# Layer normalisations inside the attention loop: where they are applied, and when probabilities are transposed

**Profile.** How to read it: one execution, slowest core, us unless ns; L and a number is a source line. 1 busy time by engine, 2 the same in 40 slices (tenths; PEclk the granted TensorE clock), 3 DMA queues, 4 the chain that set the end, 5 groups by cost and what they waited for, 6 DMA issues and landing times.

```text
span 475.7 us, 8144 instructions
## 1 busy us (share of the span) xinstructions
PE 396.0 (83%) x2616; PEld 351.4 (74%) x2616; DVE 334.6 (70%) x777; ACT 177.9 (37%) x330; POOL 165.0 (35%) x152
## 2 busy tenths in 40 slices
PE   4998678778796878788478559996799999999994
PEld 4786467758685767777368458984799999998884
DVE  2749778988798787977875897528465555675663
ACT  3363134352353334433333415245244444443320
POOL 2272542344211622325211285700750004430750
PEclk9999679999998999979967659887799999999999
DMA  8910639520101010010600005430344446744341
GB/s 231 316 24 8 107 57 346 173 26 7 20 0 19 8 17 10 2 25 2 183 7 1 0 0 186 146 112 0 135 153 134 149 143 180 223 131 158 108 134 44
DMA packets 63105, 44.33 MB, mean 93 GB/s; under 512 B 30068, under 2 KB 59876, under 8 KB 63076
## 3 DMA queue, kind: packets, MB, share of 16 engines
q1 hardware_dynamic: 60003, 35.55, 26.6%
q0 software_dynamic: 3072, 8.39, 5.6%
HBM read 22.48 MB, written 20.19 MB: 90 GB/s over the span
## 4 chain that ended last, share of the span: by engine, by line
PE 53%; DVE 23%; issue 9%; POOL 7%; ACT 4%; DMA 2%; SPq 1%; DVEq 1%; POOLq 0%
PE psS L292 6%; PE psS L293 6%; PE psS L294 6%; POOL c_prob L481 4%; PE psO L292 4%; PE psO L294 3%; PE psO L293 3%; DVE c_neg_max L1158 3%; DVE c_exp L1166 3%; PE psM L292 3%; PE psM L294 2%; PE psM L293 2%; PE psE L1559 2%; PE psE L292 2%; DVE c_sum L1173 2%
## 5 line engine op out<-in xcount | busy, mean ns | idle before, releaser
L481 POOL TENSOR_TENSOR c_prob<-c_exp,c_inv 128x616 f32<-128x616 f32 x32 | 41.8, 1368 | 126.4 <-DVE c_inv L1175 70.5
L533 POOL DMA_INDIRECT y_back<-ys_dram,slot_i x32 | 31.8, 994 | 75.1 <-DMA ys_dram<-y_rows 58.6
L1559 PE MATMUL psE<-ident,c_prob 128*128 128x128 f32 x160 | 30.0, 308 | 27.9 <-DVE c_probT_lo L864 19.5
L1559 PEld LDWEIGHTS psE<-ident,c_prob 128*128 128x128 f32 x160 | 20.2, 154 | 33.7 <-DVE c_probT_lo L864 25.9
L864 DVE TENSOR_TENSOR c_probT_lo<-psE,c_probT_hi 128x512 fp32r<-128x512 f32 (+1 forms) x48 | 28.6, 596 | 23.0 <-ACT c_probT_hi L563 22.6
L522 POOL DMA_INDIRECT xs_dram<-xn,slot_i x32 | 31.6, 987 | 33.4 <-DVE slot_i L1046 24.4
L563 ACT ACTIVATE c_probT_hi<-psE 128x512 fp32r<-128x512 f32 (+1 forms) x48 | 25.2, 525 | 40.1 <-PE psE L1559 40.1
L630 ACT ACTIVATE c_exp<-c_exp 128x616 f32<-128x616 f32 x32 | 22.6, 716 | 37.3 <-DVE c_exp L1166 37.3
L864 DVE TENSOR_TENSOR hT_lo<-psS,hT_hi 128x512 fp32r<-128x512 f32 x24 | 16.6, 691 | 25.7 <-ACT hT_hi L563 25.7
L292 PE MATMUL psS<-e_w_hi,xsT_lo 128*128 x96 | 29.7, 309 | 3.5 <-DVE xsT_lo L864 3.3
L1166 DVE TENSOR_TENSOR c_exp<-psS,c_neg_max 128x308 f32<-128x308 f32 x64 | 27.6, 473 | 3.4 <-POOL c_prob L481 0.2
(11 more groups left out here) (258 smaller groups left out, 1368.6 us busy)
## 6 DMA issues: line engine op xcount, KB each, us to landing
xs_dram<-xn SPq DMA_DIRECT2D x2, 3072.0 KB, 15.7
xs_rows<-xs_dram SPq DMA_DIRECT2D x24, 256.0 KB, 3.0
ys_dram<-y_rows SPq DMA_DIRECT2D x24, 256.0 KB, 2.2
e_w_lo<-in_L_ffn_ew SPq DMA_DIRECT2D x16, 256.0 KB, 4.8
x<-in_x SPq DMA_DIRECT2D x1, 1536.0 KB, 9.2
s_raw<-in_L_ffn_sw SPq DMA_DIRECT2D x3, 512.0 KB, 9.7
out_x<-x SPq DMA_DIRECT2D x3, 512.0 KB, 3.5
vb<-v_dram SPq DMA_DIRECT2D x64, 20.0 KB, 2.2
```

The source lines that it names most:

```text
L481: g.tensor_tensor(c_prob[:, f, 0:KEYS, :].rearrange("p k h -> p h k"), c_exp[:, f, :, :], rep(c_inv[:, f, :], 2, [P, HT, KEYS]), ALU.mult) ...
L533: g.indirect_dma_start(out=y_back[:, t % ROWS_BACK, k, :], out_offset=None, in_=ys_dram[h], in_offset=bass.IndirectOffsetOnAxis(ap=slot_i[ ...
L1559: last = t_.transpose(psE[:, (g - 4 * n) * P:(g - 4 * n + 1) * P], c_prob[:, f, c * KROWS:(c + 1) * KROWS, :].rearrange("p k h -> p (k h)" ...
```

**Starting point.**

| what | value |
|---|---|
| time, median of 3 runs | 476.49 us |
| time of the profiled execution | 477.45 us, its span 475.7 us |
| PE busy | 396.0 us (83%) |
| VectorE busy | 334.6 us (70%) |
| ScalarE busy | 177.9 us (37%) |
| GpSimd busy | 165.0 us (35%) |
| chain that ended last | PE 53%, VectorE 23%, issue 9%, GpSimd 7%, ScalarE 4% |
| 115 to 180 us, a loop stretch of 65 us | PE 51.28, VectorE 52.38, ScalarE 25.28, GpSimd 17.92 us busy |

**Computes.**

```python
# x: (8, 256, 256), ctx: (8, 77, 256); one decoder layer, three residual parts
x = x + self_attn(layernorm(x))         # causal, one head of 256
x = x + cross_attn(layernorm(x), ctx)   # 16 heads of 16, 77 keys, mask, biases
x = x + moe(layernorm(x))               # shared FFN and 8 routed experts, top 2

def layernorm(x):
    m, v = mean(x), var(x)
    return (x - m) / sqrt(v + 1e-5)     # no learned scale or shift
```

**Change tried.** Both normalisations of the loop are computed on ScalarE as `rstd * x + shift`, one activation for each tile of 128x256. VectorE only forms the small `shift = -mean * rstd` (for 12 tiles once before the loop, for 4 tiles in each round). The applications stand in ScalarE's program at the start of the round and, in the middle, between `out_hi` and the first `probs_hi` of tile 2. `transpose_probs` waits for half 0 before group 0 and for half 1 before group 1, where it waited for both before group 0. `normalise` of half 0 waits until group 1 of the tile before is transposed, that of half 1 until group 2 is, where half 0 waited for all three. Two lists of semaphores for expert weights become one. The normalisations outside the loop stay on VectorE.

```diff
--- before.py
+++ after.py
@@ -89,6 +89,8 @@
         mv1 = sb("mv1", [P, NT - TP, 2])
         var_eps1 = sb("var_eps1", [P, NT - TP])
         rstd1 = sb("rstd1", [P, NT - TP])
+        shift_n = sb("shift_n", [P, TP])
+        shift_1 = sb("shift_1", [P, NT - TP])
         wait_carrier = sb("wait_carrier", [P, 1])
         xn = sb("xn", [P, TP, D])
         s_w1, s_w3 = (Split(n, [P, DT, FS]) for n in ("s_w1", "s_w3"))
@@ -226,7 +228,7 @@
         ld_ctx, ld_mask, ld_small, ld_x0, ld_x = (sem(n) for n in ("ld_ctx", "ld_mask", "ld_small", "ld_x0", "ld_x"))
         ld_w = [sem(f"ld_w{n}") for n in range(7)]
         ld_s = sem("ld_s")
-        ld_e1, ld_e2 = ([sem(f"ld_{w}_{e}") for e in range(NE)] for w in ("e1", "e2"))
+        ld_e = [sem(f"ld_e_{e}") for e in range(NE)]
 
         consts = sem("consts")
         wT_done, wT_copied = sem("wT_done"), sem("wT_copied")
@@ -240,6 +242,7 @@
         ln_stats, ln_mv, ln_var, ln_rstd, xn_ready = (
             sem(n) for n in ("ln_stats", "ln_mv", "ln_var", "ln_rstd", "xn_ready"))
         ln1_stats, ln1_mv, ln1_var, ln1_rstd = (sem(n) for n in ("ln1_stats", "ln1_mv", "ln1_var", "ln1_rstd"))
+        ln_shift, ln1_shift = sem("ln_shift"), sem("ln1_shift")
         xt_done, xt_hi, xt_lo = sem("xt_done"), sem("xt_hi"), sem("xt_lo")
 
         u_done, u_hi, u_lo = sem("u_done"), sem("u_hi"), sem("u_lo")
@@ -369,10 +372,10 @@
 
             sp.wait_ge(q_lo, 2 * PAIRS)
             for e in range(NE):
-                sp.dma_start(f32(e_w1_lo[:, e, :, :]), rows(ew1[e])).then_inc(ld_e1[e], 16)
+                sp.dma_start(f32(e_w1_lo[:, e, :, :]), rows(ew1[e])).then_inc(ld_e[e], 16)
             sp.wait_ge(xo_added, 2 * PAIRS)
             for e in range(NE):
-                sp.dma_start(f32(e_w2_lo[:, e, :, :]), rows(ew2[e])).then_inc(ld_e2[e], 16)
+                sp.dma_start(f32(e_w2_lo[:, e, :, :]), rows(ew2[e])).then_inc(ld_e[e], 16)
 
             def block_rows(of, j):
                 h, at = divmod(j, STEPS)
@@ -476,8 +479,8 @@
             def normalise(p, t, f):
 
                 pool.wait_ge(xs_inv, nth(8, p, 2 * t + f))
-                if f == 0 and (t > 0 or not first_pair(p)):
-                    pool.wait_ge(et_done, 12 * p + 3 * t)
+                if t > 0 or not first_pair(p):
+                    pool.wait_ge(et_done, 12 * p + 3 * t - 1 + f)
                 g.tensor_tensor(c_prob[:, f, 0:KEYS, :].rearrange("p k h -> p h k"), c_exp[:, f, :, :],
                                 rep(c_inv[:, f, :], 2, [P, HT, KEYS]), ALU.mult).then_inc(xs_norm, 1)
 
@@ -598,6 +601,21 @@
                 w, raw_w = ((s_w1, s_raw1), (s_w3, s_raw3), (s_w2, s_raw2))[n]
                 copy(w.hi[:, :, :], raw_w[:, :, :]).then_inc(sw_hi, 1)
 
+            def norm_scale_ahead(p):
+                for t in range(TP):
+                    at = TP * (p - 1) + t
+                    last = a.activation(xn[:, t, :], x[:, TP * p + t, :], ACT.Identity, bias=shift_1[:, bass.ds(at, 1)],
+                                        scale=rstd1[:, bass.ds(at, 1)])
+                last.then_inc(xn_ready, 1)
+
+            def norm_scale(p):
+                act.wait_ge(ln_shift, p)
+                a.nop(nofuse=True)
+                for t in range(TP):
+                    last = a.activation(xn[:, t, :], x[:, TP * p + t, :], ACT.Identity, bias=shift_n[:, t:t + 1],
+                                        scale=rstd[:, t:t + 1])
+                last.then_inc(xn_ready, 1)
+
             def transposed_hi(r, f):
                 act.wait_ge(xt_done, 2 * r + (f + 1))
                 copy(xnT.hi[:, f, :], psM[:, f, :]).then_inc(xt_hi, 1)
@@ -658,7 +676,7 @@
 
             def expert_weights_hi(n):
                 second, e = divmod(n, NE)
-                act.wait_ge((ld_e1[e], ld_e2[e])[second], 16)
+                act.wait_ge(ld_e[e], 16 * (second + 1))
                 hi, lo = ((e_w1_hi, e_w1_lo), (e_w2_hi, e_w2_lo))[second]
                 copy(hi[:, e, :, :], f32(lo[:, e, :, :])).then_inc(ew_hi, 1)
 
@@ -728,7 +746,9 @@
             exps(0, 1, 0)
             exps(0, 1, 1)
             act.wait_ge(v_stored, 16 * V_STORES)
+            act.wait_ge(ln1_shift, 1)
             with act.Fori(0, PAIRS - 1) as i:
+                norm_scale_ahead(i + 1)
                 probs_hi(i, 0, 0)
                 probs_hi(i, 0, 1)
                 transposed_hi(2 * i + 2, 0)
@@ -748,6 +768,7 @@
                 exps(i, 2, 1)
                 probs_hi(i, 1, 2)
                 out_hi(i, 0)
+                norm_scale(i + 1)
                 probs_hi(i, 2, 0)
                 transposed_hi(2 * i + 3, 0)
                 probs_hi(i, 2, 1)
@@ -949,13 +970,13 @@
                 dve.wait_ge(ln1_mv, 1)
                 d.tensor_scalar(var_eps1[:, :], mv1[:, :, 1], EPS, None, ALU.add).then_inc(ln1_var, 1)
 
-            def norm_apply_ahead(p):
+            def norm_shift_ahead():
                 dve.wait_ge(ln1_rstd, 1)
-                for t in range(TP):
-                    at = TP * (p - 1) + t
-                    last = d.tensor_scalar(xn[:, t, :], x[:, TP * p + t, :], mv1[:, bass.ds(at, 1), 0],
-                                           rstd1[:, bass.ds(at, 1)], ALU.subtract, ALU.mult)
-                last.then_inc(xn_ready, 1)
+                d.scalar_tensor_tensor(shift_1[:, :], mv1[:, :, 0], -1.0, rstd1[:, :], ALU.mult, ALU.mult).then_inc(ln1_shift, 1)
+
+            def norm_shift(p):
+                dve.wait_ge(ln_rstd, p + 2)
+                d.scalar_tensor_tensor(shift_n[:, :], mv[:, :, 0], -1.0, rstd[:, :], ALU.mult, ALU.mult).then_inc(ln_shift, 1)
 
             def norm_apply(r, p, out=xn):
                 dve.wait_ge(ln_rstd, r + 1)
@@ -1242,8 +1263,8 @@
             shift(0, 1, 0)
             shift(0, 1, 1)
             dve.wait_ge(v_stored, 16 * V_STORES)
+            norm_shift_ahead()
             with dve.Fori(0, PAIRS - 1) as i:
-                norm_apply_ahead(i + 1)
                 probs_lo(i, 0, 0)
                 probs_lo(i, 0, 1)
                 transposed_lo(2 * i + 2, 0)
@@ -1270,7 +1291,7 @@
                 self_add(i + 1, 1)
                 norm_2_stats(i + 1)
                 shift(i, 3, 0)
-                norm_apply(i + 2, i + 1)
+                norm_shift(i + 1)
                 probs_lo(i, 2, 0)
                 shift(i, 3, 1)
                 transposed_lo(2 * i + 3, 0)
@@ -1550,8 +1571,8 @@
 
             def transpose_probs(p, t, n):
 
-                if n == 0:
-                    pe.wait_ge(xs_norm, nth(8, p, 2 * t + 1))
+                if n < 2:
+                    pe.wait_ge(xs_norm, nth(8, p, 2 * t + n))
                 if t + n > 0:
                     pe.wait_ge(et_lo, 12 * p + 3 * t + n)
                 for g in range(4 * n, min(4 * n + 4, DT * EC)):
```

**Forecast.** The prediction took a chain between VectorE and TensorE to bound the loop. Gain 1.6 less loss 0.5, about 1.1 us for each of three rounds, 3.3 us, plus 0.9 after the loop: 476.5 - 4.2 = 472.3 us, range 467.5 to 476.5.

**Effect.** Run time went up by 1.7%.

The changed kernel took 487.05 us, median of six runs (484.4 to 488.19); the kernel before, on the same chip, 478.47 us. The ratio is 1.0174, interval 1.0122 to 1.0226: slower by about 8.3 us (0.0174 x 478.47), where 4.2 us less had been forecast.

The account below looks back on a forecast made before the run.

Parts of the forecast that it names:

- A 128x256 pass of ScalarE takes 387 ns; four are 1.2 to 1.6 us.: First normalisation of a round, moved to ScalarE: one pass takes 387 ns, four overlapping passes 1.2 to 1.6 us by estimate.
- A loss of 0.3 to 0.7 us a round: Start of each round: ScalarE's copy behind the first normalisation ends about 120.9 instead of 120.44, losing 0.3 to 0.7 us.
- The second takes VectorE 1.86 us, and ScalarE idles for 2.85 us; there the work fits.: Mid-round: the second normalisation, 1.86 us on VectorE, was to fit into ScalarE's 2.85 us idle before 148.77.
- VectorE's next maximum, forecast 1.2 us earlier: Mid-round, after the second normalisation: VectorE's maximum, at 150.85 us before, was to come about 1.2 us earlier.
- The finer waits: In each round, TensorE's 2.33 us wait goes: maximum 1.2 us earlier, later transposes add 0.4, together 1.6 us gained.
- After the loop 0.9 us.: After the loop: one of two GpSimd passes runs before the last transposes end, worth up to 1.3 us, counted 0.9.
- The rival: ScalarE's program order: if four passes exceed 2 us, copies at both places come 1 us late; near 478 us, no separate chance.

**Why the prediction was wrong.**

The kernel took 487.05 us, outside the range of 467.5 to 476.5 and on the other side of the time before. The main cause: each of the two normalisations cost about 6 us on ScalarE, and the finer waits (each for half a tile of probabilities only) gave back about 5.5. With the finer waits alone the kernel took 474.4 us, with the first normalisation on ScalarE besides 480.55, with the second instead 480.4; the kernel before took 480.5 beside them. These add up to 6.5 us of the 8.3 measured, a difference that the intervals allow.

The first normalisation cost by its place. The four ScalarE passes of 585 ns, 2.06 us together, stand in front of a copy on which VectorE and TensorE wait. In the second round the copy came 0.96 us late, TensorE idled 2.33 us instead of 1.43, its clock fell, and its next eight transposes took 1.91 us instead of 1.03. That cost 6.94 us over three rounds, and with one line moved, the passes behind the copy, it was gone (with only this normalisation on ScalarE 480.55 us in front, 475.2 us behind). The second cost by what it takes, as far as the traces show: the normalised tokens, for which TensorE waits, came 1.06 us later, in front of the copy and behind it.

**"A 128x256 pass of ScalarE takes 387 ns; four are 1.2 to 1.6 us."** This is the first step that failed. The 387 ns were those of a copy with its scale given as a constant. The normalisation reads scale and bias from per-partition tiles, and took 585 ns on the same shape, four of them 2.06 us. The Trainium skill, "ScalarE: Activation LUTs", section "What ACT_TABLE_LOAD costs", gives 186 ns + 0.833 ns an element with constant scale and bias, about 93 ns more for each [128,1] pointer operand, and an overlap of 93 ns between passes: by estimate 186 + 213 + 2 x 93 = 585 ns for one and 585 + 3 x 492 = 2,061 ns for four. The trace agrees to the nanosecond for one and with 2.06 us for four.

**"A loss of 0.3 to 0.7 us a round" at the first place.** The right mechanism, the copy behind the passes, at a quarter of its size: 1.9 to 2.0 us in the second and third rounds, 3.0 in the first, where the copy came 1.97 us late. In the later rounds about 1 us is the late copy; as much again is TensorE at a granted clock of 0.82 to 0.84, where it had been 1.00. One round with the old waits and the passes in front shows the parts: its clock stayed at 1.00 in spite of the same wait, and it lost 0.87 us. The prediction added up durations as they stood, and didn't ask what a longer wait can make of the matmuls behind it. The Trainium skill says of this, in "TensorE: Matmul & The Clock Gate", section "Part 1: The HAM clock gate (the "warmup" mystery)", that the throttled clock is the default and activity releases it. The clock back at 1.00 with the copy on time agrees.

**"The second takes VectorE 1.86 us, and ScalarE idles for 2.85 us; there the work fits."** This is the second step that failed: the term was put at nothing. The work fitted, and that was not the question. The idle time ended just when the tokens were wanted. On VectorE the 1.86 us began as soon as the statistics were there. On ScalarE they became a shift on VectorE (0.69 us), a hand-over, and 2.07 us, with TensorE waiting at the end; the tokens came 1.06 us later, and in most rounds TensorE's clock fell again. VectorE's next maximum, forecast 1.2 us earlier, started 5.57 us after the copy of the first attention output in the second round of the changed kernel, where it had been 5.53. Against the kernel with the finer waits alone (474.4 us), this normalisation on ScalarE cost some 6 us (480.4). Putting the copy in front of these passes made the copy early and left the tokens as late; that kernel's 477.69 us leaves open whether a small part comes back.

**The finer waits.** That TensorE's wait of 2.33 us for the second half of the probabilities would go was right. The gains of the forecast, 1.6 us a round and 0.9 behind the loop, come to 5.7 us; the finer waits alone, with both normalisations on VectorE, brought the kernel to 0.9886 of before, by estimate 5.5 us of 480.5 (interval of the ratio 0.9788 to 0.9984), with 4.32 us gained in the stretch around the second normalisation (22.33 to 18.01). That the sizes meet is luck in part, as the forecast reckoned its gain with that normalisation on ScalarE, where it didn't come. In the changed kernel it is buried: the transposes of tile 2 start early, at 154.55 us in the second round, and their copy starts at 159.11, behind the passes.

**"After the loop 0.9 us."** The step held: GpSimd's first pass there started 3.29 us after the loop's last exponential, where it had been 5.08, and the first attention output behind the loop was copied 0.5 to 0.9 us sooner in every kernel with the finer waits. The size isn't settled. The part behind the loop got 0.91 us shorter in the profile of the changed kernel and 0.73 with the finer waits alone, but 2.2 and 2.5 us longer in the profiles of the two kernels with the passes behind the copy, which have the same waits; what made it longer there wasn't tried.

**The rival.** The prediction named ScalarE's program order as the strongest way to end not faster, if four passes took over 2 us, and put it at 478 us. They did take over 2 us, and the copy at the first place came 0.96 us late as it says. The price was too low since it held only the late copies: not the clock, and at the second place not the late tokens.

**What to carry to other kernels.**

Before work is moved to an engine with idle time, look at what the engine does next in its program and who waits for it: the work belongs behind the instruction that the chain wants, and here that one line decided 5 us. Ask also what the move can bring: with its passes behind the copy the first normalisation on ScalarE ended at 475.2 us, no faster than on VectorE (474.4). Take the length of the new instruction from a row with the same kinds of operands, not only the same shape. And when the work itself is on the chain, as the second normalisation was, a hand-over to a slower engine can be a loss even if that engine is idle 60% of the time. Here a wait on TensorE that grew by a microsecond cost two where its clock fell.

**What the runs showed of the hardware.**

- A ScalarE pass over 128x256 with per-partition scale and bias took 585 ns; one with a constant scale 387 ns, one with a per-partition bias alone, in the self-attention's exponentials, 466.
- TensorE's granted clock tended to fall with waits of this length, without being settled by them. In the second and third rounds, with 1.41 to 1.43 us idle before the second group of transposes of the first tile, it stood at 1.00 up to the copies of the transposed tokens; with 2.32 to 2.35 us it stood at 0.79 to 0.84 in five rounds and at 1.00 in one. The stretch around the second normalisation, with 2.94 us idle, showed 0.72, 0.79 and, once, 1.00.
- The shift of 128x4 took VectorE 0.69 us in every round, while the same operation on 128x12, once ahead of the loop, took 0.16. VectorE's normalisation in that place was longer too than the one at the start of the round (1.86 us against 1.38). The shift ended within 0.1 us of GpSimd's product of the probabilities in all twelve rounds of the four kernels that have it (in the changed kernel's second round 156.35 + 0.69 = 157.04, the product 155.80 + 1.31 = 157.11). So it may have waited for that product; no run separates the two.
